# Two-layer attention and expert kernel: q/k projected a unit earlier, output round trips spread out, v copied by ScalarE

## The edit

The q/k work for job n+4 moves one unit forward (turning at unit 1, projection at units 3 and 4, first part at unit 4, rest at unit 5; the second part stays). In the second layer the turning of the late half's output, its scaling, the turning of the merged output and the projection of v each move one unit back. The copy of v moves from VectorE (four instructions) to ScalarE (two). It no longer adds the second layer's bias `bv`; instead `bv @ wo` is added once to the output bias, as softmax weights sum to one.

```diff
-LATE_O = (5, 4)
+V_TURN = (5, 3)
+O_TURN = (3, 2)
+LATE_O = (6, 4)
@@ TensorE
-                    if u == 2 and hf == 1 and is_job(n + 4):
+                    if u == 1 and hf == 1 and is_job(n + 4):
                         turn_x(i, par, n)
-                    if u == 2 and hf == 0 and is_job(n - 1):
+                    if u == O_TURN[n <= B] and hf == 0 and is_job(n - 1):
                         turn_o(i, par, n, -1, 1)
-                    if u == MAX_TURN[n < B] + 1:
-                        if hf == 0 and is_job(n + 1):
-                            score_v(i, par, n)
+                    if u == V_TURN[n < B] and hf == 0 and is_job(n + 1):
+                        score_v(i, par, n)
-                    if u in (4, 5) and hf == 1 and is_job(n + 4):
-                        score_qk(i, par, n, u - 4)
+                    if u in (3, 4) and hf == 1 and is_job(n + 4):
+                        score_qk(i, par, n, u - 3)
@@ TensorE, slot 0, before its two halves and between them
+                    pe.wait_ge(bv_spread, 1)
+                    nc.tensor.matmul(ps_acc[1][:, 0:D], bv_rep[:], w_out[:, 1], start=True, stop=True,
+                                     skip_group_check=True).then_inc(bv_projected, 1)
                 step(i, par, n, 0)
+                if n == 0:
+                    pe.wait_ge(bias_folded, 1)
@@ ScalarE
+            def copy_v(i, par, n):
+
+                k, p = n + 1, (par + 1) % 2
+                job = 2 * i + par + 1
+                act.wait_ge(v_scored, job + 1)
+                if k == 0:
+                    act.wait_ge(zeros_ready, 2)
+                if k >= 2:
+                    act.wait_ge(pv_done, 2 * (job - 1))
+                for blk in range(BLK):
+                    head = v_aug[:, p, blk].rearrange("p (w a) c -> p w (a c)", a=2)
+                    dst = bass.AP(head.tensor, head.offset, [head.ap[0], [64, HH], [48, 2], [1, HD]])
+                    ins = nc.scalar.activation(dst, ps_mv[:, blk * P:(blk + 1) * P].rearrange("p (w a d) -> p w a d", w=HH, a=2),
+                                               ACT.Copy)
+                ins.then_inc(v_ready, 1)
-                    if u == 2 and hf == 1 and is_job(n + 4):
-                        copy_xT(i, par, n)
+                        if hf == 1 and is_job(n + 4):          # at u == 1
+                            copy_xT(i, par, n)
+                    if u == V_TURN[n < B] + 1 and hf == 0 and is_job(n + 1):
+                        copy_v(i, par, n)
-                    if u == 5 and hf == 1 and is_job(n + 4):
+                    if u == 4 and hf == 1 and is_job(n + 4):
                         first_qk(i, par, n)
@@ VectorE (its copy_v is gone)
-                        if u == MAX_TURN[n < B] + 2 and is_job(n + 1):
-                            copy_v(i, par, n)
+                        if u == 5 and is_job(n + 4):
+                            rest_qk(i, par, n)
                         if u == 5 and is_job(n - 1) and layer_of(n - 1) == 0:
                             normalise_y(i, par, n)
-                        if u == 6 and is_job(n + 4):
-                            rest_qk(i, par, n)
@@ VectorE, slot 0
+                    nc.vector.tensor_copy(bv_rep[:], bv_col[:].to_broadcast([P, P])).then_inc(bv_spread, 1)
                 step(i, par, n, 0)
+                if n == 0:
+                    dve.wait_ge(bv_projected, 1)
+                    nc.vector.tensor_tensor(bo_all[:, 1], ps_acc[1][:, 0:D], bo_all[:, 1], ALU.add).then_inc(bias_folded, 1)
```

More of the change, by code:

```diff
@@ L137, in seq_postln_kernel @@
         ln1 = sb("ln1", [P, 2])
-        bv_all = sb("bv_all", [P, D])
+        bv_col = sb("bv_col", [P, 1])
+        bv_rep = sb("bv_rep", [P, P])
         bo_all = sb("bo_all", [P, 2, D])
@@ L264, in seq_postln_kernel @@
         v_ready = sem("v_ready")
+        bv_spread = sem("bv_spread")
+        bv_projected = sem("bv_projected")
+        bias_folded = sem("bias_folded")
         acc_copied = sem("acc_copied")
@@ L424, in _ @@
                 sp.dma_start(ln1[:, t:t + 1], v.unsqueeze(1)).then_inc(consts_in, 16)
-            sp.dma_start(bv_all[:], bv.partition_broadcast(P)).then_inc(consts_in, 16)
+            sp.dma_start(bv_col[:], bv.unsqueeze(1)).then_inc(consts_in, 16)
             for t, v in enumerate((ln2_g, ln2_b)):
@@ L965, in rest_qk @@
                 ins.then_inc(qk_rested, 1)
[L967 to L984, removed]
             def invert_denominators(i, par, n, d, hf):
@@ L1307, in add_bias @@
                 hold(pool, xres_in[par], 16 * (i + 1))
+                if n == B:
+                    hold(pool, bias_folded, 1)
                 if n >= 1:
```

## The computation

```python
# layer 1: causal attention, then layer norm
q, k, v = split_heads(x @ Wq), split_heads(x @ Wk), split_heads(x @ Wv)
scores = where(causal, -inf, q @ k.T / sqrt(8))
x = layernorm(x + merge(softmax(scores) @ v) @ Wo + bo)

# layer 2: attention without a mask, then a routed feed-forward
hn = layernorm(x) * ln1_g + ln1_b
q, k, v = split_heads(hn @ wq + bq), split_heads(hn @ wk + bk), split_heads(hn @ wv + bv)
x1 = x + merge(softmax(q @ k.T / sqrt(8)) @ v) @ wo + bo
hn2 = layernorm(x1) * ln2_g + ln2_b
idx = argmax(hn2 @ gate_w + gate_b)                     # one of 8 experts per token
x = layernorm(x1 + (relu(hn2 @ w1[idx] + b1[idx]) @ w2[idx] + b2[idx]))
```

## Baseline

| | before |
|---|---|
| median of 3 runs | 701.51 us |
| the profiled execution: own time / span | 696.18 / 694.3 us |
| TensorE (PE) busy | 574.8 us, 83% |
| VectorE (DVE) busy | 485.5 us, 70% |
| ScalarE (ACT) busy | 413.8 us, 60% |
| GpSimd (POOL) busy | 436.1 us, 63% |
| mean granted TensorE clock | 0.959 |

### One profiled run, no edit

One profiled execution on the slowest core, in us unless ns is written; L12 is line 12 of the kernel. 1 busy time (PEld: TensorE's weight loads), 2 busy tenths in 40 slices (PEclk: granted clock), 3 DMA queues, 4 the chain that ended last, 5 costly groups with the idle time before them and its releaser, 6 DMA issues.

```text
span 694.3 us, 18832 instructions
## 1 busy us (share of the span) xinstructions
PE 574.8 (83%) x6008; PEld 339.3 (49%) x6009; DVE 485.5 (70%) x1368; ACT 413.8 (60%) x974; POOL 436.1 (63%) x958
## 2 busy tenths in 40 slices
PE   3699999998999999797888888888888883599992
PEld 1355555555555554343443343343433341599992
DVE  4355777777777776977788887887888825277672
ACT  2125666666666665666666666666676671377772
POOL 7025777777777886734565666666665575177774
PEclk9999999999999998989999999999999996699997
DMA  4635797465454453634344444444443001433320
GB/s 121 123 79 133 162 183 164 96 122 115 104 126 94 95 119 85 112 83 93 83 93 89 103 101 101 101 102 102 101 87 79 26 25 55 131 90 91 93 68 12
DMA packets 76627, 68.49 MB, mean 99 GB/s; under 512 B 10724, under 2 KB 67703, under 8 KB 76544
## 3 DMA queue, kind: packets, MB, share of 16 engines
q1 hardware_dynamic: 67632, 55.79, 37.8%
q10 hardware_dynamic: 5952, 4.73, 2.8%
q0 software_dynamic: 2960, 6.91, 2.7%
HBM read 44.36 MB, written 22.71 MB: 97 GB/s over the span
## 4 chain that ended last, share of the span: by engine, by line
PE 70%; DVE 11%; issue 7%; ACT 5%; POOL 4%; DMA 2%; SPq 1%; DVEq 0%; POOLq 0%
PE ps_acc L553 15%; PE ps_max L484 14%; DVE negmax L949 7%; PE ps_max L491 6%; PE ps_x L601 6%; PE ps_max L746 4%; PE ps_acc L611 3%; PE ps_mv L574 3%; PE ps_acc L625 3%; PE ps_acc L758 3%; PE ps_exp L522 2%; DVE rest L962 2%; PE ps_exp L746 2%; PE ps_acc L618 2%; PE ps_mv L758 2%
## 5 line engine op out<-in xcount | busy, mean ns | idle before, releaser
L949 DVE TENSOR_REDUCE negmax<-ps_max 128x2 f32<-128x512 f32 (+1 forms) x448 | 302.5, 683 | 125.1 <-PE ps_max L491 69.3
L784 ACT ACTIVATE probs<-ps_exp 128x512 f32<-128x512 f32 x448 | 258.7, 594 | 97.1 <-PE ps_exp L522 90.0
L484 PE MATMUL ps_max<-qk_ops 61*128 61x256 bf16 (+1 forms) x1024 | 176.9, 270 | 67.1 <-DVE negmax L949 39.9
L522 PE MATMUL ps_exp<-qk_ops 64*128 64x256 bf16 (+1 forms) x1024 | 168.0, 266 | 2.1 <-ACT probs L784 1.7
L484 PEld LDWEIGHTS ps_max<-qk_ops 61*128 61x128 bf16 x1024 | 64.3, 97 | 153.4 <-issue 79.0
L553 PE MATMUL ps_acc<-probs,v_aug 128*32 128x256 f32 (+1 forms) x2048 | 128.3, 369 | 0.2 <-ACT probs L784 0.2
L1278 POOL TENSOR_SCALAR_AFFINE_SELECT probs<-probs 128x256 f32<-128x256 f32 (+1 forms) x192 | 90.4, 482 | 51.7 <-ACT probs L784 50.7
L553 PEld LDWEIGHTS ps_acc<-probs,v_aug 128*32 128x32 f32 x2048 | 54.5, 111 | 53.3 <-issue 23.5
L491 PE MATMUL ps_max<-causal_g,shifted_b 64*128 64x256 bf16 (+2 forms) x384 | 80.1, 291 | 0.0
L522 PEld LDWEIGHTS ps_exp<-qk_ops 64*128 64x128 bf16 x1024 | 62.8, 95 | 7.0 <-ACT probs L784 5.4
L1291 POOL CAST m_parts<-negmax 128x16 bf16<-128x16 f32 x64 | 12.6, 196 | 79.5 <-DVE negmax L949 79.4
(11 more groups left out here) (144 smaller groups left out, 950.1 us busy)
## 6 DMA issues: line engine op xcount, KB each, us to landing
parts_dram<-parts SPq DMA_DIRECT2D x32, 384.0 KB, 3.4
qk_ops<-parts_dram SPq DMA_DIRECT2D x64, 192.0 KB
qk_ops<-parts_dram SPq DMA_DIRECT2D x64, 128.0 KB
trow<-rows_dram SPq DMA_DIRECT2D x39, 130.0 KB, 2.0
qk_ops<-parts_dram SPq DMA_DIRECT2D x64, 64.0 KB
x_dram<-yn SPq DMA_DIRECT2D x16, 129.0 KB, 6.1
xin<-x_dram SPq DMA_DIRECT2D x16, 129.0 KB, 2.4
xin<-in_L_attn_x_dram SPq DMA_DIRECT2D x16, 128.0 KB, 2.8
```

What stands on the lines that cost most here:

```text
L484: last = nc.tensor.matmul(bank[:, a * nk:(a + 1) * nk], q_ops[at:at + MAX_ROWS, r, h, blk * P:(blk + 1) * P], k_ops[at:at + MAX_ROWS, r, h ...
L522: last = nc.tensor.matmul(bank[:, w * nq:(w + 1) * nq], k_ops[at:end, r, h, kb * P:(kb + 1) * P], q_ops[at:end, r, h, q0:S], start=(w == 0 ...
L784: nc.scalar.activation(probs[:, hf, u], ps_exp[u % 2][:], ACT.Exp, scale=SCALE).then_inc(exp_done, 1)
L949: nc.vector.tensor_reduce(dst, src, AX.X, ALU.max, negate=True).then_inc(max_reduced, 1)
```

## Measured

Faster: a run takes 5.9% less time than it did.

The changed kernel takes 659.73 us (median of 4 runs, 658.96 to 660.5) against 700.86 us of the kernel before on the same chip (4 runs, 697.69 to 705.75): a ratio of 0.941, with a 95% interval of 0.935 to 0.947, so 41 us less. The profiled executions lie closer, 35.6 us apart by their spans, because the one of the kernel before (696.18 us) was shorter than all of its four runs here.

What follows compares the result with a forecast made beforehand. TensorE, working in order, was taken to stand still where VectorE or ScalarE falls two units behind. Gains of 26 us less charges of 6 and 1 us gave net 19 us off 701.5 us: 683 us, 80% range 669 to 699 us.

Steps and rivals of the forecast that it cites:

- the q/k chain: Both layers: projecting q and k a unit earlier removes 11 us of first-layer waits and 12 us in the second.
- the term for the wider round trips: Second layer: wider round trips return all 2.5 us that TensorE waits for copied maxima ahead of the v projection.
- The charge of 7 us for ScalarE's copies and the folding of the bias: ScalarE's v copies, 17 us over 32 jobs, charged at a third, 6 us, plus 1 us for folding the bias once.
- The rival: ScalarE's copies between exponentials make TensorE wait: all 17 us land, 7 us come back, 712 us; slower by over 1%: 0.09.

## Review

### Why the prediction forecast the right direction and too small a gain

The prediction was 683 us, 80% range 669 to 699 us; measured were 659.73 us, below the range. (A job is one sequence in one layer, 16 in each. It runs in two halves of 6 or 8 units; in each unit TensorE scores for a row maximum, which VectorE takes, and for exponentials, which ScalarE takes.)

The main cause of the gain is the q/k chain, and the prediction named it. Before the change the second projection of q and k stood behind 16 value matmuls on TensorE; ScalarE waited about 1 us per second-layer job for it with exponentials behind, VectorE's rest and ScalarE's second part followed, and TensorE waited for the exponentials in turn. Moving this chain alone one unit forward took 30.0 us off (700.41 to 670.39 us), nearly three quarters of the 41 us.

Its size was put at 23 us: 60% of the first layer's waits for maxima, 11 us; a third of 18.2 us of waits for maxima and 60% of 10.3 us for exponentials in the second layer, 12 us. In the first layer it was less: with the chain alone moved, that layer's last job was through 7.5 us earlier (its last copy of a merged output at 293.15 instead of 300.60 us). Between 60 and 277 us the waits for maxima fell from 14.7 to 0.5 us, but a wait of 5.7 us for GpSimd's split of the maxima and one of 5.1 us for exponentials came in their place, with the chain alone as with all of the change. In the second layer it was more: the stretch from that copy to the last one fell by 18.8 us with the chain alone, against the 12 us allowed. The waits themselves were priced about right: TensorE's idle time fell by 0.90 us in each of 11 usual jobs (3.18 to 2.28 us), 9.9 us. Two things that stood on no list of waits made the rest for the most part. TensorE's busy time for the same 162 matmuls fell by 0.42 us per job (14.66 to 14.24 us), 4.6 us in all, for a reason that is not shown. And every third second-layer job of the kernel before ran about 1.1 us longer (18.94 against 17.84 us) at a granted clock of 0.91, 3.3 us in the trace for three such jobs among 11, and none of these came with the chain moved. That the shorter waits are what kept the clock up was not tried; with the projection of q and k alone moved, single jobs of 19.85 us still came.

The step that failed worst is the term for the wider round trips, in which a result of TensorE goes to ScalarE or VectorE and back. The prediction gave them "all of 2.5", the waits ahead of the v projection that name a moved instruction. Alone they took 14.1 us off (698.76 to 684.68 us). What they really change is which of TensorE's own blocks share a unit: before, the projection of the merged output (0.71 us) and the gate's matmuls (0.51 us) stood together ahead of unit 7's scores, VectorE stood 0.84 us and ScalarE 0.74 us without work, and TensorE then waited 0.59 us for the maximum that came late. Changing only the unit of the merged output's turn cut the undisturbed job by 0.55 us, of 0.70 us for all of them, and the kernel by 7.6 us. The prediction counted that wait, listed under maxima, to the q/k work; with the q/k chain alone moved it was still 0.59 us. In the trace of the round trips alone, 0.70 us in 11 jobs and 2.3 us in the last two jobs of the second layer make 10 us; 3.3 us more is that none of the 11 ran at a lower clock, for which the schedule is not shown to be the cause.

The charge of 7 us for ScalarE's copies and the folding of the bias met the size of the loss with the v copy alone moved, 705.77 against 698.76 us (5 us by the ratio of 1.008), but not its reason. The rival was that ScalarE becomes what TensorE waits for. TensorE's waits for exponentials stayed at 8.7 us over nine second-layer jobs, so the rival did not appear. A job grew by 0.17 us, by its rows because the copies stood on ScalarE ahead of the copy that the gate's matmuls need; the larger part of the loss in the trace was jobs at a lower clock, five of 11 instead of three. With the round trips widened the copies of v stand a unit later, behind that copy, and no cost shows: jobs took 17.13 us with round trips and copy moved together, 17.14 us with the round trips alone, at ratios of 0.979 and 0.978 to the kernel before, whose intervals leave room for a few us. So the forecast sum was 23 + 2.5 - 7, about 19 us; with measured terms it is 30.0 + 14.1 and nothing to deduct, 44 us, and 41 us were had.

### What to carry to other kernels

When an in-order engine feeds others through two banks, look for the units in which its own side blocks pile up, and for loops of two or three engines that start behind such a block: the waits they cause come units later and under other names. Move the whole chain, since moving only its head moved the wait to the next link (9.7 us instead of 30.0 us). Taking work off an engine that stands waiting around it gave nothing here, and on the engine that gets it the work can stand ahead of a copy that another engine needs: VectorE was relieved of 0.5 us per job, a job became 0.17 us longer, and the kernel 0.8%. Look also at what no list of waits has: the busy time of the same work and the granted clock.

### What the runs showed of the hardware

The times of equal kernels went with the granted clock. Of the 20 runs of the kernel before that stand beside the experiments, those at a mean clock of 0.959 took 696.4 and 696.5 us, and the one at 0.943 took 704.81 us. In the trace of the kernel before the clock falls in single stretches; before one fall TensorE was busy in 1.75 of 3.70 us, without one wait as long as 1 us (the longest 0.96 us), and behind it the clock went to 0.50, at about 477.1 us, and came back about 3.4 us later:

```profile
473.00:476.70 3.70, 1.75 (x22) 0.77 (x20) 2.75 (x6) 2.79 (x6) 3.49 (x8) 1.00 0.81 158
476.70:478.00 1.30, 1.30 (x20) 0.58 (x16) 1.09 (x2) 0.73 (x2) 1.11 (x4) 0.64 0.77 148
478.00:479.00 1.00, 1.00 (x12) 0.13 (x4) 0.74 (x2) 0.37 (x1) 0.64 (x1) 0.50 0.56 90
```

That is the lower of the two levels, 1.2 against 2.4 GHz; TensorE shows as busy throughout, and a matmul of the scores (61x256) took 0.39 to 0.42 us there instead of 0.27 us. A stretch nearly as idle in the kernel with all but the q/k chain (1.98 of 3.50 us busy, 449.5 to 453.0 us) kept a clock of 1.00, so the runs don't settle what decides it; no run tried the clock by itself. The Trainium skill says in "TensorE: Matmul & The Clock Gate", section "What's actually happening", that "the default state is throttled, and activity releases the throttle"; the trace agrees in so far as the 0.50 came behind a stretch of little activity.

VectorE's product of two small tensors (128x16) in the routing took 1.17 us where one with an operand from PSUM, of the same shape, took 0.17 us (458.47 us), and the same product without a GpSimd operation beside it 0.18 us (the last two of 16). It started just after an operation of GpSimd and ended with it; in the kernel before:

```profile
459.65 1.16 POOL L1303 TENSOR_TENSOR parts<-rest,parts 128x512 bf16<-128x512 f32 x1
459.67 1.17 DVE L1104 TENSOR_TENSOR at<-at,onehot_b 128x16 f32<-128x16 f32 x1
```

After the change it met a shorter one, and took 0.61 us:

```profile
465.96 0.73 POOL L1383 TENSOR_TENSOR rows<-yg,ln_all 128x256 f32<-128x256 f32 x1
466.10 0.61 DVE L1113 TENSOR_TENSOR at<-at,onehot_b 128x16 f32<-128x16 f32 x1
```

The Trainium skill's page "SBUF — State Buffer", section "Who interferes with whom", has a VectorE instruction with both inputs in SBUF contend with a GpSimd instruction that reads SBUF, since the second input comes through a read interface that the two share; the trace agrees in both kernels' rows above, with ends that fall within 0.03 us of each other. It does not for every GpSimd instruction: in the changed kernel the product at 538.53 us took 0.17 us amid GpSimd's normalising of rows (`yn_rows`, 537.20 to 538.78 us), which reads one large tensor from SBUF where the two above read two. How much of the 0.5 us per job lay on the path was not tried; of TensorE's waits for maxima in this job, at 449.63 and 458.65 us, neither comes behind the product.
